# The last two of 32 sequences take their experts densely, by pairs of experts over 512 tokens

**Profile.** The page is one execution under the profiler, slowest core; times in us unless marked ns, Lnnn a source line. Parts: engine busy times, 40 slices in busy tenths (PEclk is TensorE's granted clock), DMA queues, the critical chain, the costliest instruction groups (busy, mean ns, idle before and its releaser), DMA issues.

```text
span 2481.7 us, 42864 instructions
## 1 busy us (share of the span) xinstructions
PE 1469.6 (59%) x11377; PEld 1165.6 (47%) x11377; DVE 1372.1 (55%) x6253; ACT 704.3 (28%) x1474; POOL 1854.9 (75%) x1940
## 2 busy tenths in 40 slices
PE   4555566777667766677777776556665555554000
PEld 3444455555545555555566565445544444443000
DVE  5567666666666556666656666566653333333222
ACT  1111233343223333333333333223332222222000
POOL 6777777767677777777777777777777777777776
PEclk8777788888778777788888887778887766776555
DMA  6974336656537776666678887747888888887222
GB/s 234 395 262 146 98 113 184 193 171 177 166 96 224 223 215 172 188 181 180 181 222 244 235 229 227 211 122 233 235 250 255 252 244 242 245 248 211 70 73 61
DMA packets 570883, 490.53 MB, mean 198 GB/s; under 512 B 59793, under 2 KB 527506, under 8 KB 570642
## 3 DMA queue, kind: packets, MB, share of 16 engines
q1 hardware_dynamic: 509202, 361.85, 48.1%
q0 software_dynamic: 61440, 125.95, 18.3%
HBM read 298.81 MB, written 188.74 MB: 196 GB/s over the span
## 4 chain that ended last, share of the span: by engine, by line
POOL 35%; PE 20%; DVE 16%; issue 15%; DMA 5%; SPq 5%; DVEq 3%; ACT 1%; POOLq 0%
POOL y_got L508 18%; POOL x_dram L497 11%; POOL gath L484 5%; DMA x_rows<-x_dram 4%; PE ps_u L1045 4%; PE ps_b L948 3%; SPq L406 2%; PE ps_y L1055 2%; PE ps_x L910 2%; PE ps_e L1011 2%; DVE xn L704 2%; SPq L402 1%; PE ps_a L973 1%; DVE spent L858 1%; DVE stats L682 1%
## 5 line engine op out<-in xcount | busy, mean ns | idle before, releaser
L497 POOL DMA_INDIRECT x_dram<-xn,idx x768 | 752.3, 980 | 259.6 <-issue 232.0
L508 POOL DMA_INDIRECT y_got<-y_dram,idx x768 | 728.8, 949 | 234.1 <-issue 232.9
L1045 PE MATMUL ps_u<-x_cols,w_exp 128*64 128x128 f32 x4352 | 393.8, 338 | 146.2 <-DVE hid L879 144.3
L484 POOL DMA_INDIRECT gath<-emb,ids x384 | 367.6, 957 | 118.2 <-issue 115.7
L1045 PEld LDWEIGHTS ps_u<-x_cols,w_exp 128*64 128x64 f32 x4352 | 312.6, 172 | 207.5 <-issue 203.5
L870 DVE SCALAR_TENSOR_TENSOR acc<-y_got,weight,acc 128x128 f32<-128x128 f32 x768 | 270.9, 353 | 227.9 <-DMA y_got<-y_dram,idx 168.4
L910 PE MATMUL ps_x<-ident,x_rows 128*128 128x128 f32 x1088 | 210.5, 326 | 271.0 <-DMA x_rows<-x_dram 270.5
L879 DVE TENSOR_TENSOR hid<-gated,ps_u 128x256 f32<-128x256 f32 x272 | 113.4, 417 | 394.2 <-ACT gated L548 393.8
L910 PEld LDWEIGHTS ps_x<-ident,x_rows 128*128 128x128 f32 x1088 | 151.6, 167 | 339.5 <-DMA x_rows<-x_dram 297.2
L544 ACT ACTIVATE x_cols<-ps_x 128x512 f32<-128x512 f32 x272 | 162.1, 596 | 406.2 <-PE ps_x L910 404.2
L1055 PE MATMUL ps_y<-w_exp,hid 64*128 64x128 f32 x2176 | 242.2, 352 | 0.8 <-ACT y_rows L558 0.8
(11 more groups left out here) (165 smaller groups left out, 2179.3 us busy)
## 6 DMA issues: line engine op xcount, KB each, us to landing
w_exp<-experts SPq DMA_DIRECT2D x1088, 128.0 KB
x_rows<-x_dram SPq DMA_DIRECT2D x272, 256.0 KB
y_dram<-y_rows SPq DMA_DIRECT2D x272, 256.0 KB
x_dram<-y_rows SPq DMA_DIRECT2D x12, 4096.0 KB, 27.9
x_dram<-xn,idx POOLq DMA_INDIRECT x768
y_got<-y_dram,idx POOLq DMA_INDIRECT x768
out<-res SPq DMA_DIRECT2D x32, 256.0 KB
acc<-out SPq DMA_DIRECT2D x32, 256.0 KB, 4.4
```

What stands on the lines that cost most here:

```text
L484: pool.indirect_dma_start(gath[:, s % GATH_RING, n, c, :], None, emb[n], bass.IndirectOffsetOnAxis(ap=ids[:, n, at:at + 1], axis=0)).then_ ...
L497: pool.indirect_dma_start(x_dram[g % BUFS], bass.IndirectOffsetOnAxis(ap=idx[:, s, c, k:k + 1], axis=0), xn2[:, s % XN_RING, c, :], None). ...
L508: pool.indirect_dma_start(y_got[:, r % YG_RING, k, :], None, y_dram[g % BUFS][0:QUADS[g] * QUAD * P, :], bass.IndirectOffsetOnAxis(ap=idx[ ...
L1045: last = pe.matmul(ps_u[above, at], w_exp[:, q % W_RING, j, half * INTER:(half + 1) * INTER], chunk(x_cols[:, q % 2, :], j), start=True, s ...
```

**Old kernel.**

| | before |
|---|---|
| median of 3 runs | 2481.24 us (2478.87 to 2483.46) |
| the profiled execution's own time | 2483.45 us |
| span of the profile | 2481.7 us |
| mean granted clock of TensorE | 0.768 |
| GpSimd (POOL) busy | 1854.9 us, 75% |
| TensorE (PE) busy | 1469.6 us, 59% |
| VectorE (DVE) busy | 1372.1 us, 55% |
| ScalarE (ACT) busy | 704.3 us, 28% |
| moved by DMA | 490.53 MB, 198 GB/s |

**Task.**

```python
# x: (32, 512) bytes.  h: (32, 512, 128)
h = concat(emb_2[ids2], emb_3[ids3], emb_4[ids4]) @ proj_w.T + proj_b
h = h + attention(layernorm(h))            # linear attention with decay
xf = layernorm(h)                          # then the feed-forward:
scores = xf @ w_gate.T                     # 64 experts
top_vals, top_idx = top_k(scores, 6)
comb = zeros.at[token, top_idx].set(softmax(top_vals))   # 6 weights a token
x1 = silu(einsum('td,eid->tei', xf, w1)); x3 = einsum('td,eid->tei', xf, w3)
y = einsum('tei,eid->ted', x1 * x3, w2)    # inner size 64 for each expert
routed = einsum('ted,te->td', y, comb)     # only 6 of 64 weights are not zero
out = h + routed + silu(xf @ w_sg.T) * (xf @ w_su.T) @ w_sd.T
```

**Change tried.** The last two sequences are no longer sent, sorted or fetched. Their gate weights are transposed and stored to DRAM (`comb_dram`). After the quads are through, 64 units are run: each takes one pair of experts (two times 64 inner columns side by side) over the 512 tokens of one sequence, multiplies by the gate weights, which a DMA has spread over 64 partitions for each expert, and adds up in PSUM. The groups become 4, 8, 8, 8, 2. Units stand only in rounds without quads, nine a round; by the new `rounds()` there are 54 rounds: quads at five a round in rounds 32 to 45, no fetch in round 40, fetches in rounds 41 to 50, units in rounds 46 to 53.

```diff
+DENSE = 2
+ROUTED = SEQS - DENSE
+EXPERT_PAIRS = EXPERTS // 2
+BATCH = 2
-GROUPS = (4, 8, 8, 8, 4)
+GROUPS = (4, 8, 8, 8, 2)
+PAIR_RING, SPREAD_RING, UNIT_LEAD = 8, 12, 10
+UNITS_BESIDE, UNITS_ALONE = 0, 9
 def quads_in(t, fetches):
-    if t >= SEQS + 2:
+    if t >= ROUTED + 2:
         return 5
     return 11 if fetches else 6
+def unit_stream():
+    stream, ends = [], []
+    for first in range(0, DENSE, BATCH):
+        batch = range(first, min(first + BATCH, DENSE))
+        units = [("unit", d, p) for p in range(EXPERT_PAIRS) for d in batch]
+        stream += units[:2] + ends + units[2:]
+        ends = [("end", d, 0) for d in batch]
+    return stream + [("none", 0, 0)] * 2 + ends
 def rounds():
...
+        u = []
+        if t >= SEQS + 2:
+            u = stream[next_u:next_u + (UNITS_BESIDE if q else UNITS_ALONE)]
...
 # SyncE's queue
+            def load_unit(n):
...
+                if n == 0 or pair_of(unit_of[n - 1]) != pair:
+                    if pair >= PAIR_RING:
+                        sp.wait_ge(s_low_ps, units_through(pair - PAIR_RING))
+                    sp.dma_start(w_pair[:, pair % PAIR_RING, :], expert_pairs[p, :, :]).then_inc(s_w_pair[pair % PAIR_RING], 16)
+                if p == 0:
+                    sp.wait_ge(s_comb_store, 16 * (d + 1))
+                if n >= SPREAD_RING:
+                    sp.wait_ge(s_weighed, n - SPREAD_RING + 1)
+                sp.dma_start(spread[:, n % SPREAD_RING, :],
+                             comb_dram[d, 2 * p:2 * p + 2, :][:, None, :].to_broadcast([2, INTER, SEQ_LEN])
+                             ).then_inc(s_spread[n % SPREAD_RING], 16)
...
 # ScalarE
+            def unit_gate(e):
+                n = unit_no[e]
+                act.wait_ge(s_gate_ps, n + 1)
...
+                if n >= 2:
+                    act.wait_ge(s_weighed, n - 1)
+                act.activation(silu[:, n % 2, :], ps_a[:, :], ACT.Silu).then_inc(s_silu, 1)
...
 # VectorE
+            def unit_hidden(e):
+                n = unit_no[e]
+                dve.wait_ge(s_silu, n + 1)
+                dve.wait_ge(s_lin_ps, n + 1)
+                dve.tensor_tensor(silu[:, n % 2, :], silu[:, n % 2, :], ps_b[:, :], ALU.mult).then_inc(s_product, 1)
+                dve.wait_ge(s_spread[n % SPREAD_RING], 16 * (n // SPREAD_RING + 1))
+                dve.drain()
+                dve.tensor_tensor(weighed[:, n % 2, :], silu[:, n % 2, :], spread[:, n % SPREAD_RING, :],
+                                  ALU.mult).then_inc(s_weighed, 1)
+            def dense_sum(d):
+                part = dense_acc[:, d % BATCH, :, :]
+                dve.wait_ge(s_dense_back[d % BATCH], 16 * (d // BATCH + 1))
+                dve.wait_ge(s_end_ps, d + 1)
+                dve.tensor_tensor(part, chunked(ps_a), part, ALU.add).then_inc(s_dense_sum, 1)
...
                     if slot % 2 == 1 and t:
                         for s in combine[t - 1]:
                             add_up(s, slot // 2)
...
+                    for _, e, low in slot_units(t, slot):
+                        if e[0] == "unit":
+                            unit_hidden(e)
+                        if e[0] == "end":
+                            dense_sum(e[1])
                     for q, u, y in slot_ticks(t, slot):
...
 # TensorE
+            def unit_raise(i, e, low):
+                if e[0] == "unit":
+                    n = unit_no[e]
...
+                        pe.wait_ge(s_silu, n)
...
+                    pe.matmul(ps_a[:, :], w_pair[:, pair % PAIR_RING, 0:P], dense_x[:, e[1], :],
+                              start=True, stop=True).then_inc(s_gate_ps, 1)
+                if low[0] == "unit":
...
+                    pe.wait_ge(s_weighed, m + 1)
...
+                    pe.matmul((ps_d, ps_e)[d % BATCH][:, :], w_pair[:, pair_of(low) % PAIR_RING, 2 * P:3 * P], weighed[:, m % 2, :],
+                              start=(p == 0), stop=(p == EXPERT_PAIRS - 1)).then_inc(s_low_ps, 1)
+                if e[0] == "unit":
+                    if n:
+                        pe.wait_ge(s_product, n)
+                    pe.matmul(ps_b[:, :], w_pair[:, pair % PAIR_RING, P:2 * P], dense_x[:, e[1], :],
+                              start=True, stop=True).then_inc(s_lin_ps, 1)
+                if e[0] == "end":
...
+                    transposes(ps_a, [chunk(dense_t[:, e[1] % BATCH, :], c) for c in range(CHUNKS)], s_end_ps)
```

More of the change, by code:

```diff
@@ L55, in quads_in @@
 def quads_in(t, fetches):
-    if t >= SEQS + 2:
+    if t >= ROUTED + 2:
         return 5
     return 11 if fetches else 6
+def unit_stream():
[6 more added lines that the diff above has]
+    return stream + [("none", 0, 0)] * 2 + ends
 def rounds():
-    dispatch, quads, combine = [], [], []
-    next_q, next_c = 0, 0
+    dispatch, quads, combine, units = [], [], [], []
+    next_q, next_c, next_u = 0, 0, 0
+    stream = unit_stream()
     done_q = [0, 0]
     t = 0
-    while next_c < SEQS:
-        d = [t - 2] if 0 <= t - 2 < SEQS else []
+    while next_c < ROUTED or next_u < len(stream):
+        d = [t - 2] if 0 <= t - 2 < ROUTED else []
         c = []
-        if next_c < SEQS and done_q[-1] >= QUAD0[GROUP_OF[next_c] + 1]:
+        if next_c < ROUTED and done_q[-1] >= QUAD0[GROUP_OF[next_c] + 1]:
             c = [next_c]
@@ L80, in rounds @@
             next_q += 1
+        u = []
+        if t >= SEQS + 2:
+            u = stream[next_u:next_u + (UNITS_BESIDE if q else UNITS_ALONE)]
         done_q.append(next_q)
         next_c += len(c)
+        next_u += len(u)
         dispatch.append(d)
@@ L85, in rounds, with build @@
         combine.append(c)
+        units.append(u)
         t += 1
-    return dispatch, quads, combine
-def build(nc, x, emb, proj_t, rows, basis_t, coeff_t, wg_t, sg_t, su_t, sd_t, experts, x_dram, y_dram, out):
+    return dispatch, quads, combine, units
+def build(nc, x, emb, proj_t, rows, basis_t, coeff_t, wg_t, sg_t, su_t, sd_t, experts, expert_pairs, x_dram, y_dram, comb_dram, out):
     ctx = ExitStack()
@@ L149, in build @@
         xn2_t = sb("xn2_t", [P, SEQ_LEN])
+        dense_x = sb("dense_x", [P, DENSE, SEQ_LEN])
+        comb_t = sb("comb_t", [EXPERTS, SEQ_LEN])
+        w_pair = sb("w_pair", [P, PAIR_RING, 3 * P])
         s_gate_t = sb("s_gate_t", [P, SHARED, SEQ_LEN])
@@ L191, in build @@
         spent = sb("spent", [P, CHUNKS, TOP_K, EXPERTS], F16)
-        idx = sb("idx", [P, SEQS, CHUNKS, TOP_K], U32)
-        weight = sb("weight", [P, SEQS, CHUNKS, TOP_K])
+        idx = sb("idx", [P, ROUTED, CHUNKS, TOP_K], U32)
+        weight = sb("weight", [P, ROUTED, CHUNKS, TOP_K])
         x_rows = sb("x_rows", [P, X_RING, QUAD, P])
@@ L224, in build @@
         tmp_f = early[:, base + 4 * W:base + 7 * W].rearrange("p (a t) -> p a t", a=3)
+        spread = gath[:, :, :, :, :].rearrange("p a n c d -> p (a n) (c d)")
+        silu, weighed, dense_t, dense_acc = s_gate_t, s_hid_t, emb_t, h2
         id_f = h1[:, 0:NGRAMS, :]
@@ L307, in build @@
         s_out = [sem(f"s_out{b}") for b in range(ACC_RING)]
+        s_comb = sem("s_comb")
+        s_combt_ps = sem("s_combt_ps")
+        s_combt = sem("s_combt")
+        s_comb_store = sem("s_comb_store")
+        s_w_pair = [sem(f"s_w_pair{b}") for b in range(PAIR_RING)]
+        s_spread = [sem(f"s_spread{b}") for b in range(SPREAD_RING)]
+        s_gate_ps = sem("s_gate_ps")
+        s_silu = sem("s_silu")
+        s_lin_ps = sem("s_lin_ps")
+        s_product = sem("s_product")
+        s_weighed = sem("s_weighed")
+        s_low_ps = sem("s_low_ps")
+        s_dense_t = sem("s_dense_t")
+        s_end_ps = sem("s_end_ps")
+        s_dense_back = [sem(f"s_dense_back{b}") for b in range(BATCH)]
+        s_dense_sum = sem("s_dense_sum")
+        s_dense_out = [sem(f"s_dense_out{b}") for b in range(BATCH)]
         block = ctx.enter_context(nc.Block())
-        dispatch, quads, combine = rounds()
+        dispatch, quads, combine, units = rounds()
         ROUNDS = len(quads) + 3
@@ L315, in build @@
         combine += [[]] * 3
+        units += [[]] * 3
         last_quad = QUAD0[-1] - 1
@@ L347, in slot_ticks, with slot_units, units_to, ends_to @@
             return tick_plan[t][n * slot // SLOTS:n * (slot + 1) // SLOTS]
+        stream = unit_stream()
+        unit_no = {}
+        for e in stream:
+            if e[0] == "unit":
+                unit_no[e] = len(unit_no)
+        unit_of = list(unit_no)
+        position0 = [sum(len(units[k]) for k in range(t)) for t in range(ROUNDS)]
+        def slot_units(t, slot):
+            n = len(units[t])
+            at = range(position0[t] + n * slot // SLOTS, position0[t] + n * (slot + 1) // SLOTS)
+            return [(i, stream[i], stream[i - 2] if i >= 2 else ("none", 0, 0)) for i in at]
+        def units_to(i):
+            return sum(1 for e in stream[:i] if e[0] == "unit")
+        def ends_to(i):
+            return sum(1 for e in stream[:i] if e[0] == "end")
+        def pair_of(e):
```

(154 more changed lines are left out.)

**Estimate beforehand.** The prediction took GpSimd to bound the kernel to its end. It summed 2481 - 120 (fewer operations) + 20 (gap) + 42 (tail) = 2423 us, and predicted 2424 us, range 2400 to 2465.

**Outcome.** New time over old: 1.0579, so slower.

| | before | with the change |
|---|---|---|
| median | 2480.27 us (4 runs) | 2624.61 us (4 runs, 2621.22 to 2626.6) |
| ratio | | 1.0579, 95% interval 1.056 to 1.0597 |
| span of the profile | 2481.7 us | 2623.1 us |
| mean granted clock of TensorE | 0.768 | 0.784 |
| GpSimd busy | 1854.9 us | 1766.1 us |

What follows compares the result with a forecast made beforehand.

Steps and rivals of the forecast that it cites:

- VectorE's two passes and the 256 KB spread load of a unit fit under 2.7 us: In the dense units from round 46, VectorE's work and the gate-weight load stay within TensorE's 2.7 us a unit.
- TensorE's matmuls cost 2.7 us a unit at the full clock: In the dense units, three 128x128x512 matmuls at 0.90 us each make 2.7 us; about 5 at half clock.
- a forecast of 3.0: Beside the last fetches, 54 units take about 165 us, or 3.0 us each, which nearly full clock allows.
- The strongest way to end slower: Clock stays near half as sums interrupt units: 64 at 4.5 us from about 2215 us, 2518 us; slower had chance 0.05.
- Fewer indirect DMAs save 120 us: On GpSimd, two sequences fewer take away 96 operations of 1.25 us each, 120 us.
- a gap of about 20 us is given back in round 40: Round 40 has five quads and no fetch; GpSimd waits for the fourth group's last quad's store, about 20 us.
- about 100 were forecast: GpSimd, fetching rows of y at the end, finishes about 100 us earlier, near 2375 us instead of 2475.
- 42 us behind the last fetch: After the last sum, ten units take 27 us; last sum, copy, transposes, addition and store about 15 us.

**Why the prediction was wrong.**

The main cause of the measured outcome is one DMA's access pattern. The spread of two gate rows over 128 partitions was written as [2, 64, 512]; it ran as two streams of 2 KB packets (exactly two in flight for 290 of the 378 us in which there were any), 5.4 us for 256 KB, and it and what queued behind it fed the 64 dense units at 5.3 us each. With 64 outermost, and the inner columns of the weights reordered to match, the same kernel took 2421.0 us in place of 2624.6 us: 204 us, more than the whole loss of 144 us. With the change's own order of the weights and two DMAs of [64, 512] for each unit it took 2430.7 us, so it was not the reordering. The Trainium skill, "DMA: Bandwidth & Descriptors", section "Rules for kernel authors", states it: an outermost dimension smaller than 16, such as a leading broadcast of c copies or here a leading pair of rows, confines a DMA to at most that many engines. The traces agree: mostly two packets in flight with 2 outermost, up to 20 or 21 with 64.

Point by point:

- **"VectorE's two passes and the 256 KB spread load of a unit fit under 2.7 us, as the DMA share falls to 0.28 there."** The passes did, with 0.69 us each. The spread load is the step that failed, and it alone took the time out of the range. The share is a mean over 16 engines; it says how much is free, not how many engines one DMA can use. The rows of before allowed an estimate: 275 GB/s at a share of 0.91 are 18.9 GB/s for one engine, so 256 KB on two engines would take 6.9 us, and 64 of them 440 us. Measured were 5.3 us a unit.
- **TensorE's matmuls cost 2.7 us a unit at the full clock.** Right in size. Where nothing was late, units of the change followed each other at 2.57 us; with 64 outermost they took 2.96 us with the sums between them, against a forecast of 3.0.
- **The strongest way to end slower was a low clock, because sums interrupt the units.** The outcome was slower, but by another cause, and 107 us above the time given for this one (2518 us forecast, 2624.6 us measured). The granted clock did fall, to about 0.8 in the units, and it was 1.00 once the loads came in time, with the same sums in the same order. The low clock came from the gaps that the late DMAs made.
- **Fewer indirect DMAs save 120 us, a gap of about 20 us is given back in round 40.** Right as a mechanism, and in size with 64 outermost: the wait for the fourth group's store was then 21.7 us, and the last fetch began at 2379.5 us against 2472.6 us before, 93 us earlier where about 100 were forecast. In the change itself that wait was 51.6 us, because in round 33 the loads of ten units held SyncE's queue for 52 us, ahead of the loads of the quads. The prediction had no term for that. Moving those loads to round 45 cut the wait to 11.3 us but the time only to 2617.3 us.
- **42 us behind the last fetch.** 41 us with 64 outermost; 164 us in the change.

The difference of 201.6 us between the two spans divides as the starts of the units' first matmuls show: 49.7 us before the first unit (2274.1 against 2224.4 us), 147.9 us from the first unit to the last (334.4 against 186.5 us), 4.0 us behind it. With 52 of the 64 spreads left out the kernel took 2471.2 us, which separates the same two parts: it keeps the late start (2274.2 us) and loses the slow pace (2.98 us a unit). The idea of the change, to take work from a full GpSimd and give it to a TensorE that was idle at the end, thus saves 2.5% (ratio 0.9745, 0.9729 to 0.9761) where the spread has 64 outermost, and costs 5.8% where it has 2.

**What to carry to other kernels.**

Before a new DMA is booked at the free share of the DMA engines, look at the outermost dimension of its access: with 2 there, this DMA had two streams, and here it was enough to write the broadcast with the large repeat outermost (2421.0 us) or to cut it in one DMA for each row (2430.7 us). Where a profile shows DMA shares of 0.2 to 0.4 and yet ordinary loads land in 14 us in place of 4, look for one DMA that holds a few engines; here the others waited behind it. And a low clock beside gaps need not be their cause: here it was 0.8 beside the gaps and 1.00 when they were gone.

**What the runs showed of the hardware that was not expected.**

- A DMA on two streams delays DMAs that have many: the untouched 192 KB load of the units' weights landed in 14.4 us beside it and in 3.6 us beside the spread with 64 outermost, the 256 KB load that a sequence's sums start from in 13.4 and 3.9 us. Of the 128 packets of a load of weights the first 112 started within 1.0 us and the last 16, an eighth, took 7.3 us more, against 0.4 us with 64 outermost. The Trainium skill, "DMA: Bandwidth & Descriptors", section "Issuing engines are not separate DMA queues", has all DMAs run on the same 16 engines, whichever engine started them. These landings agree in so far as the loads share engines; all of them came from SyncE, so they do not test another issuer.
- It also delays the queue that issues. SyncE's issue of one load of weights took 6.1 us and of two spreads about 7 us once a few spreads were under way, against 0.6 and 1.2 us with 64 outermost; so the loads of ten units held up for 52 us everything that stood behind them in program order.
- Packets of 2 KB were not slow in themselves, though 64 of them read the same row: their median was 0.084 us with 2 outermost and with 64. What differed was how many were in flight at once.
